# An attention and mixture kernel on eight cores: other places for the normalization of the first chunk, for the preparation of the x tiles, and for two gate units

## The chip, the cores and the metric

The kernel runs on one Trainium2 chip, on all 8 of its cores. Each core computes one of the eight batch items by itself; the cores exchange nothing. The metric is the device time in microseconds of the slowest core. The kernel before took 597.14 us (median of three runs, 596.95 to 597.57).

## The reference

For one batch item, x has 2048 rows and 1024 columns. The reference computes

```
xn   = (x - mean(x)) / sqrt(var(x) + 1e-5)                 # per row
q, k, v = split(xn @ w_qkv)                                # 16 heads of 64
q, k    = rotated by position, in every head type with the first bit
s    = softmax(q k^T / 8 + decay + causal) v @ w_o         # decay in half of the heads
gate = softmax(xn @ gate_w^T)                              # 8 experts
base = xn @ weight^T
lora = sum over experts of gate[e] * (xn @ U[e]^T) @ V[e]^T / 16
out  = x + s * silu(base + lora)
```

## The kernel before, in words

**Chunks, pairs and steps.** The 2048 query rows are cut into 4 chunks of 512 (c = 0 to 3), the keys into 16 tiles of 128. The 16 heads are handled as 8 pairs. A step (c, p, t) is one head pair p of one chunk against one key tile t; chunk c has 4c + 4 key tiles for each pair (causal), so the steps number 32, 64, 96 and 128 in the four chunks, 320 in all (`STEPS`). Steps 0 to 31 are chunk 0, 32 to 95 chunk 1, 96 to 191 chunk 2, 192 to 319 chunk 3. Pair m = 8c + p counts the pairs through.

**TensorE** takes steps two at a time. For an even step s it issues the scores of steps s+2 and s+3 (L583, and L589 for the decay), then a number of pieces of other matmuls ("filler", L492 and L493), then the products with the values (L609) and the softmax denominators (L628, L640) of steps s and s+1. The filler is a fixed list of units (`all_units`): the projections q, k and v of each chunk, and in chunk 3 the expert units: "g" (gate logits and low-rank part of one row tile, two short pieces), "f" (the dense expert product of one tile and half, nine pieces, the ninth of which needs the transposed gate tile `tgT`), "o" and "w" (output projection). `level_pieces` spreads the pieces over the steps, and the ends of some step pairs are moved to the end of a near gate unit (`GATE_ENDS`). The units write two banks of `psF` in turn: a unit may start only when VectorE has evicted the unit two before it.

**ScalarE** computes the exponentials of each step (L774), at t = 1 the logarithm of the previous pair's denominators (`log_den`), then their inverse (`inverse_den`), the inverse deviation of the x tiles (`inverse_deviation`, L693 and L696), the gate's exponential and the tanh of the dense expert.

**VectorE** works through a list that is ordered by step. It evicts the units of each step pair (a plain copy for v and half of q and k: L877, L882; four operations for a rotated q or k: L867, L868, L872, L875), copies the numerator of a finished pair out of PSUM at the pair's last step (`unload`, L947), multiplies it by the inverse denominators (`normalize`, L984), and prepares the x tiles 4 to 15 of the later chunks: `statistics` (L829 to L836), and three steps later `normalize_x` (L846). After that SyncE transposes the normalized tile by DMA (`transpose_x`) and loads the next x tile. The table `NORM_AT` gives for each tile the step of its statistics; deviation, normalization and transposition follow at that step + `NORM_LATER` = 3. Within one step VectorE's order is: statistics, ends of gate units, evictions, `normalize_x`, ends of rotated and expert units, reciprocals, spread, `normalize`, `unload`. ScalarE's `log_den` of a chunk 0 pair waits until `normalize` of the pair before is done, since both use the same tile `oc`.

The gate unit g(j) is evicted by VectorE (L887 to L891), its exponential is taken at a step `FINISH_AT`, four steps after its pieces end; then VectorE ends it (L924 to L930), SyncE transposes `tg` into `tgT` by DMA (L1172), and the ninth piece of f(j, 0) can start. In the kernel before g(0) is the unit ahead of the v units of chunk 3, and g(1) lies between f(0, 0) and f(0, 1), the first units of the steps of chunk 3.

Of the kernel before, what the change touches and what calls it, by code (L numbers as in the profile page):

```python
# [16 lines left out]
NT = 16  # L17
# [7 lines left out]
NC = 4  # L25
# [81 lines left out]
    return d  # L107


def proj_units(c):  # L110

    def v(i, half):
        return "v", 4 * c + i, half

    if c == 0:
        yield "q", c, 0
        yield "k", c, 0
        yield "q", c, 1
        yield "k", c, 1
        for i in range(4):  # L120
            yield v(i, 0)
        plain = [("q", c, 4), ("k", c, 4), ("q", c, 5), ("k", c, 5)] + [v(i, 1) for i in range(4)]
        rotary = [(kind, c, p) for p in (2, 3, 6, 7) for kind in ("q", "k")]
        for a, b in zip(rotary, plain):
            yield a
            yield b
    else:
        plain = [(kind, c, p) for p in (0, 1, 4, 5) for kind in ("q", "k")]
        rotary = [(kind, c, p) for p in (2, 3, 6, 7) for kind in ("q", "k")]
        for a, b in zip(plain, rotary):  # L130
            yield a
            yield b
        if c == NC - 1:
            yield "g", 0, 0
        for half in range(2):
            for i in range(4):
                yield v(i, half)


def out_units():  # L140

    for j in range(NT):
        both = 1 <= j <= 12
        yield "f", j, 0
        if j + 1 < NT:
            yield "g", j + 1, 0
        yield "f", j, 1
        if both:
            yield "o", j - 1, 0
            yield "o", j - 1, 1  # L150
    for j in range(12, NT):
        yield "w", j, 0
        yield "w", j, 1
# [20 lines left out]
NSTEP = 320  # L174
PAIR_PIECES = ((40, 40), (24, 24), (28, 22), (69, 69))
LEAST = 3
NORM_AT = {2: 4, 3: 5, 4: 6, 6: 7, 12: 8, 16: 9, 20: 10, 24: 11, 36: 12, 44: 13, 52: 14, 60: 15}
NORM_LATER = 3
PART_AT = {5: 12, 7: 13, 9: 14, 10: 15}


# [8 lines left out]
def direct_den(m):  # L190

    return m < NPAIR or m == LAST_PAIR
# [96 lines left out]

def normalize_t(m):  # L290

    return 3 if direct_den(m) else 5


def diag_before(c, p, t):
# [9 lines left out]
def build():  # L305
# [371 lines left out]
    def scalar_program(scalar):  # L677
# [89 lines left out]
        for s, (c, p, t) in enumerate(STEPS):  # L767
            pre = max(0, 128 * t - 512 * c)
            scalar.wait_ge(pe_sc, s + 1)
            if s >= NP:  # L770
                scalar.wait_ge(pe_av, s - NP + 1)
            src = psS[:, 1024 * (s % 2):1024 * (s % 2) + 1024].rearrange("p (k q) -> p k q", k=2)
            dst = P[:, 1024 * (s % NP):1024 * (s % NP) + 1024].rearrange("p (k q) -> p k q", k=2)
            scalar.activation(dst[:, :, pre:512], src[:, :, pre:512], AF.Exp,  # L774
                              bias=-M0, scale=0.125).then_inc(a_exp, 1)
            if t == 1 and s > 1 and not reciprocal_on_dve(NPAIR * c + p - 1):
                log_den(NPAIR * c + p - 1)
            if t == inverse_t(c) and s > 3 and not reciprocal_on_dve(NPAIR * c + p - 1):
                inverse_den(NPAIR * c + p - 1)
            if s - NORM_LATER in NORM_AT:  # L780
                inverse_deviation(NORM_AT[s - NORM_LATER])
            while gates < NT and FINISH_AT[UNIT_AT["g", gates, 0]] <= s:
                gate_exp(gates)
                gates += 1
            while handled < SIDE_BY[s]:
                next(side)
                handled += 1
            if s == NSTEP - 7:
                scalar.activation(gst[:, 3:4], onec[:], AF.Ln, bias=0.0, scale=1.0)
# [7 lines left out]
    def vector_program(vector):  # L797
# [238 lines left out]
        finished = handled = FIRST_UNITS  # L1036
        gates = 0
        for s, (c, p, t) in enumerate(STEPS):
            if s in NORM_AT:
                statistics(NORM_AT[s])  # L1040
            while gates < NT and FINISH_AT[UNIT_AT["g", gates, 0]] <= s:
                finish("g", gates, 0)
                gates += 1
            while handled < min(UNITS_BY[s], NUNIT - 2):
                evict(handled, *todo[handled])
                handled += 1
            if s - NORM_LATER in NORM_AT:
                normalize_x(NORM_AT[s - NORM_LATER])
            while finished < handled and (todo[finished][0] == "g"
                                          or FINISH_AT.get(finished, 0) <= s):  # L1050
                if todo[finished][0] != "g":
                    finish(*todo[finished])
                finished += 1
            if t in INV_AT and reciprocal_on_dve(NPAIR * c + p - 1) and s > 3:
                reciprocals(NPAIR * c + p - 1, INV_AT.index(t))
            if t == SPREAD_T and s > 3 and not direct_den(NPAIR * c + p - 1):
                spread_inverse(NPAIR * c + p - 1)
            if s > 3 and t == normalize_t(NPAIR * c + p - 1):
                normalize(NPAIR * c + p - 1)
            if t == 4 * c + 3 and s < NSTEP - 1:  # L1060
                unload(NPAIR * c + p)
# [78 lines left out]
    def sync_program(sync):  # L1140
        def load_x(i):
            sync.dma_start(x_stage(i), x_t[i]).then_inc(d_x[i % 4], 16)

        def transpose_x(i):
            sync.wait_ge(v_xn, i + 1)
            lo = (i // 4) * 4096
            dst = xnT[:, lo:lo + 4096].rearrange("p (d n) -> p d n", n=512)
            sync.dma_start(dst[:, :, (i % 4) * 128:(i % 4) * 128 + 128], xn_stage(i),
                           transpose=True).then_inc(d_tr[i], 16)
            if i + 4 < NT:  # L1150
                load_x(i + 4)

        def load_res(j):
            if j >= 2:
                sync.wait_ge(d_st[j % 2], 32 * (j // 2))
            sync.dma_start(res_buf(j), x_t[j]).then_inc(d_res[j % 2], 16)

        def after(kind, i, k):
            if kind in ("q", "k") and pair_is_rope(k):
                ri = rope_index(i, k, kind == "k")  # L1160
                if ri % 8 == 7 and i + 1 < NC:
                    sync.wait_ge(v_u, ri + 1)
                    sync.wait_ge(v_fill, UNIT_AT[kind, i, k] + 1)
                    sync.dma_start(trig[:], c_trig[:, (i + 1) * 2 * CW:(i + 2) * 2 * CW]).then_inc(d_trig, 16)
            elif kind == "f" and k == 0 and i < 12:
                sync.wait_ge(pe_fill, UNIT_AT["v", NT - 1, 1] + 1)
                load_res(i)
            elif kind == "g":
                sync.wait_ge(v_tg, i + 1)
                if i >= 2:  # L1170
                    sync.wait_ge(pe_fill, UNIT_AT["f", i - 2, 1] + 1)
                sync.dma_start(tgT[:, (i % 2) * ER:(i % 2) * ER + ER],  # L1172
                               tg[:, (i % 2) * ER:(i % 2) * ER + ER],
                               transpose=True).then_inc(d_tg[i % 2], 16)
                if i in PART_AT:
                    j = PART_AT[i]
                    sync.wait_ge(pe_fill, UNIT_AT["f", 3 if j < 14 else 7, 1] + 1)
                    sync.dma_start(part_buf(j), x_t[j]).then_inc(d_part[j - 12], 16)
            elif kind == "o":
                sync.wait_ge(v_out, 2 * i + k + 1)  # L1180
                sync.dma_start(y_t[i][:, 512 * k:512 * k + 512],
                               res_buf(i)[:, 512 * k:512 * k + 512]).then_inc(d_st[i % 2], 16)

        todo = list(all_units())
        for i in range(4):
            load_x(i)
        sync.wait_ge(d_wv[0], 16)
        for i in range(4, 8):
            sync.wait_ge(v_xn, i - 3)
            load_x(i)  # L1190
        handled = 0
        for s, (c, p, t) in enumerate(STEPS):
            if s - NORM_LATER in NORM_AT:
                transpose_x(NORM_AT[s - NORM_LATER])
            while handled < UNITS_BY[s]:
                after(*todo[handled])
                handled += 1
        while handled < NUNIT:
            after(*todo[handled])
            handled += 1  # L1200
        for n, (i, k) in enumerate(FINAL_POOL):
            sync.wait_ge(p_out, n + 1)
            sync.dma_start(y_t[i][:, 512 * k:512 * k + 512],
                           part_buf(i)[:, 512 * k:512 * k + 512]).then_inc(d_st[i % 2], 16)
        sync.wait_ge(d_st[0], 16 * NT)
        sync.wait_ge(d_st[1], 16 * NT)
# [30 lines left out]
```

## Time and profile before

The profiled execution took 600.07 us; its span, from the first to the last instruction of the slowest core (core 1), was 598.5 us.

| | busy us | share of the span |
|---|---|---|
| PE (matmul) | 537.4 | 90% |
| PEld (weight load) | 244.3 | 41% |
| DVE (VectorE) | 352.8 | 59% |
| ACT (ScalarE) | 326.2 | 55% |
| POOL (GpSimd) | 75.9 | 13% |

The chain of work that ended last is 74% PE, 11% DVE, 8% issue, 4% ACT and 2% DMA. Busy time is a mean over stages; a wait counts only where the engine that waits carries the chain. "PEclk" is the clock that TensorE was granted, as a share of 2.4 GHz. The eight cores differ: their spans run from 588.3 to 598.5 us, and the mean granted clock from 0.993 to 0.971.

### The profile page before, as it was taken

What the parts mean: (1) busy time and instruction counts of PE and PEld (TensorE: products, weight loads), DVE (VectorE), ACT (ScalarE), POOL (GpSimd) and SP (SyncE); (2) the same over time, 40 slices, a digit from 0 to 9 for tenths busy, and PEclk for the clock granted to TensorE, in tenths of its full rate; (3) what the DMA queues carried; (4) which work ended last, traced back from release to release, by engine and by line L of the source; (5) the groups of instructions that cost most, each with busy time, mean ns of one, the idle gap of its engine ahead of it and who ended that gap; (6) DMA issues with size and microseconds to landing.
All of it is one profiled execution on the core that took longest, in us unless ns stands there. A gap on an engine that the chain in (4) does not pass through costs nothing.

```text
span 598.5 us, 23015 instructions; the slowest of 8 cores (588.3 to 598.5 us)
## 1 busy us (share of the span) xinstructions
PE 537.4 (90%) x9220; PEld 244.3 (41%) x9220; DVE 352.8 (59%) x741; ACT 326.2 (55%) x460; POOL 75.9 (13%) x166
## 2 busy tenths in 40 slices
PE   1897988889989899999998997999999999999993
PEld 1443333334434344434443443444444444444341
DVE  6547767674576763444454335565757576575667
ACT  2213222223566577777777777565766575665750
POOL 2211111111111111011312210001010100101014
PEclk9988898899999999999999999899999999999998
DMA  8999542212001000000716301122333243211003
GB/s 193 170 214 188 117 121 55 54 55 73 3 20 38 20 19 3 3 3 2 125 22 91 55 2 40 58 75 76 110 105 102 88 130 111 74 38 42 4 3 142
DMA packets 29483, 42.54 MB, mean 71 GB/s; under 512 B 16946, under 2 KB 17074, under 8 KB 29124
## 3 DMA queue, kind: packets, MB, share of 16 engines
q1 hardware_dynamic: 24448, 28.84, 16.3%
q0 software_dynamic: 4032, 11.03, 11.6%
q8 instruction: 76, 1.25, 0.8%
q10 hardware_dynamic: 900, 1.21, 0.7%
q14 instruction: 27, 0.22, 0.1%
HBM read 40.03 MB, written 8.39 MB: 81 GB/s over the span
## 4 chain that ended last, share of the span: by engine, by line
PE 74%; DVE 11%; issue 8%; ACT 4%; DMA 2%; DVEq 1%; ACTq 0%; SPq 0%
PE psF L492 43%; PE psS L583 11%; PE psO L609 9%; PE psS L589 4%; PE psO L640 4%; ACT P L774 3%; DVE rot L867 1%; PE psO L628 1%; DVE VA L846 1%; DVE stats L829 1%; DVE QO L984 1%; DMA QO<-x 1%; DMA tgT<-tg 1%; DVE stats L830 1%; ACT oc L760 1%
## 5 line engine op out<-in xcount | busy, mean ns | idle before, releaser
L774 ACT ACTIVATE P<-psS 128x1024 bf16<-128x1024 f32 (+1 forms) x320 | 272.1, 893 | 143.0 <-PE psS L583 74.2
L492 PE MATMUL psF<-xnT,wqk 128*32 128x512 bf16 x1536 | 130.2, 395 | 13.3 <-DVE QO L877 6.1
L493 PE MATMUL psF<-xnT,wqk 128*32 128x512 bf16 x512 | 129.7, 395 | 0.0
L1118 POOL TENSOR_SCALAR_AFFINE_SELECT P<-P 128x256 bf16<-128x256 bf16 x128 | 52.9, 426 | 483.7 <-ACT P L774 483.6
L583 PE MATMUL psS<-QO,KT 64*128 64x512 bf16 (+3 forms) x640 | 103.9, 354 | 9.8 <-ACT P L774 9.5
L609 PE MATMUL psO<-P,VA 128*32 128x512 bf16 (+3 forms) x1272 | 88.6, 354 | 4.0 <-DVE oc L947 3.8
L492 PEld LDWEIGHTS psF<-xnT,wqk 128*32 128x32 bf16 x1536 | 49.2, 99 | 80.1 <-issue 42.3
L492 PE MATMUL psF<-wv,xnT 128*32 128x512 bf16 x768 | 63.3, 387 | 3.0 <-DVE KT L877 3.0
L492 PE MATMUL psF<-wqk,xnT 128*32 128x512 bf16 x768 | 64.5, 380 | 0.9 <-DVE wv L896 0.9
L493 PE MATMUL psF<-wqk,xnT 128*32 128x512 bf16 x256 | 64.1, 380 | 0.0
L493 PE MATMUL psF<-wv,xnT 128*32 128x512 bf16 x256 | 63.1, 387 | 0.0
L492 PE MATMUL psF<-wqk,QO 128*32 128x512 bf16 x732 | 60.1, 380 | 0.6 <-DVE QO L992 0.6
L493 PE MATMUL psF<-wqk,QO 128*32 128x512 bf16 x244 | 59.8, 380 | 0.0
L589 PE MATMUL psS<-ramp,onex 64*128 64x512 bf16 (+3 forms) x320 | 55.0, 347 | 0.0
L583 PEld LDWEIGHTS psS<-QO,KT 64*128 64x128 bf16 x640 | 27.5, 94 | 64.9 <-issue 59.6
L882 DVE CAST VA<-psF 128x512 bf16<-128x512 f32 x32 | 22.1, 691 | 52.3 <-PE psF L493 52.2
L867 DVE TENSOR_TENSOR rot<-psF,trig 128x512 bf16<-128x512 f32 x32 | 22.1, 690 | 52.1 <-PE psF L493 52.0
L640 PE MATMUL psO<-P,ones 128*32 128x256 bf16 (+1 forms) x996 | 52.5, 269 | 0.0
L609 PEld LDWEIGHTS psO<-P,VA 128*32 128x32 bf16 x1272 | 35.1, 98 | 38.4 <-issue 10.0
L493 PEld LDWEIGHTS psF<-xnT,wqk 128*32 128x32 bf16 x512 | 44.9, 99 | 0.0
L492 PEld LDWEIGHTS psF<-wv,xnT 128*32 128x32 bf16 x768 | 24.4, 97 | 34.2 <-issue 12.7
L492 PEld LDWEIGHTS psF<-wqk,xnT 128*32 128x32 bf16 x768 | 23.7, 96 | 34.3 <-issue 14.6
(114 smaller groups left out, 659.3 us busy)
## 6 DMA issues: line engine op xcount, KB each, us to landing
wv<-x SPq DMA_DIRECT2D x12, 512.0 KB, 3.8
y<-wv SPq DMA_DIRECT2D x24, 256.0 KB, 2.0
QO<-x SPq DMA_DIRECT2D x8, 512.0 KB, 5.0
KT<-x SPq DMA_DIRECT2D x8, 512.0 KB, 6.5
wqk<-w_qk POOLq DMA_DIRECT2D x8, 512.0 KB, 22.3
wv<-w_v POOLq DMA_DIRECT2D x2, 1024.0 KB, 24.8
wqk<-w_ffT POOLq DMA_DIRECT2D x8, 256.0 KB, 7.3
wqk<-w_o POOLq DMA_DIRECT2D x8, 256.0 KB, 6.8
```

The source lines that it names most:

```text
L492: tensor.matmul(out[lo:lo + 32, :], weights[:, lo:lo + 32], moving, start=start, stop=stop)
L493: return tensor.matmul(out[96:128, :], weights[:, 96:128], moving, start=start, stop=stop)
L583: mm = tensor.matmul(psS[:, lo + pre:lo + 512], KT[rows, kt:kt + 128], QO[rows, q + pre:q + 512], start=True, stop=not decay)
L589: mm = tensor.matmul(psS[:, lo + pre:lo + 512], onex[rows, 128 * (p // 2):128 * (p // 2) + 128], ramp[rows, x + pre:x + 512], start=False, ...
L609: tensor.matmul(home[64 * k + e:64 * k + e + 32, pre:512], v_weights(t, p, k)[:, e:e + 32], P[:, lo + pre:lo + 512], start=(t == 0 or s == ...
L628: mm = tensor.matmul(home[64 * k + e:64 * k + e + 32, 512 + pre:1024], ones64[:, e:e + 32], P[:, lo + pre:lo + 512], start=(t == 0 or s == ...
L640: mm = tensor.matmul(psO[rows, 512 + skip:768], ones64[:, 0:32], P[:, lo + skip:lo + 256], start=t == 0, stop=t == 4 * c + 2 * h + 1)
L760: scalar.activation(oc[:, 512:1024].rearrange("p (h q) -> p h q", h=2), dn[:].rearrange("p (u q) -> p u q", u=1).broadcast_to([128, 2, 256 ...
L774: scalar.activation(dst[:, :, pre:512], src[:, :, pre:512], AF.Exp, bias=-M0, scale=0.125).then_inc(a_exp, 1)
L867: vector.tensor_tensor(u, src, trig[:, CW:2 * CW], ALU.mult).then_inc(v_u, 1)
L882: vector.tensor_copy(VA[:, lo:lo + 512], src).then_inc(v_fill, 1)
L1118: gpsimd.affine_select(blk, blk, pattern=[[0, 2], [1, 128]], base=0, channel_multiplier=-1, compare_op=ALU.is_ge, fill=0.0).then_inc(p_mas ...
```

## The change

`normalize` of a chunk 0 pair goes from t = 3 to t = 1 of the next pair. The one table of the x tiles becomes three (statistics, deviation on ScalarE, normalization on VectorE with the transposition on SyncE). `normalize_x` is now the first thing in its step, ahead of the statistics and the evictions. g(0) goes behind v(15, 0) and g(1) behind v(13, 1), both among the v units of chunk 3, which are computed in the steps of chunk 2.

```
@@ proj_units
-        if c == NC - 1:
-            yield "g", 0, 0
         for half in range(2):
             for i in range(4):
                 yield v(i, half)
+                if c == NC - 1 and (half, i) in GATES_EARLY:      # GATES_EARLY = ((0, 3), (1, 1))
+                    yield "g", GATES_EARLY.index((half, i)), 0
@@ out_units
-        if j + 1 < NT:
+        if 1 <= j < NT - 1:
             yield "g", j + 1, 0
@@ tables
-NORM_AT = {2: 4, 3: 5, 4: 6, 6: 7, 12: 8, 16: 9, 20: 10, 24: 11, 36: 12, 44: 13, 52: 14, 60: 15}
-NORM_LATER = 3
+STAT_AT = {2: 4, 4: 5, 6: 6, 7: 7, 12: 8, 16: 9, 20: 10, 24: 11, 36: 12, 44: 13, 52: 14, 60: 15}
+DEV_AT = {5: 4, 7: 5, 9: 6, 11: 7, 15: 8, 19: 9, 23: 10, 27: 11, 41: 12, 49: 13, 57: 14, 65: 15}
+XN_AT = {4: 4, 6: 5, 8: 6, 10: 7, 14: 8, 18: 9, 22: 10, 26: 11, 42: 12, 50: 13, 58: 14, 66: 15}
@@ normalize_t
-    return 3 if direct_den(m) else 5
+    return 1 if direct_den(m) else 5
@@ scalar_program
-            if s - NORM_LATER in NORM_AT:
-                inverse_deviation(NORM_AT[s - NORM_LATER])
+            if s in DEV_AT:
+                inverse_deviation(DEV_AT[s])
@@ vector_program
-            if s in NORM_AT:
-                statistics(NORM_AT[s])
+            if s in XN_AT:
+                normalize_x(XN_AT[s])
+            if s in STAT_AT:
+                statistics(STAT_AT[s])
...
-            if s - NORM_LATER in NORM_AT:
-                normalize_x(NORM_AT[s - NORM_LATER])
@@ sync_program
-            if s - NORM_LATER in NORM_AT:
-                transpose_x(NORM_AT[s - NORM_LATER])
+            if s in XN_AT:
+                transpose_x(XN_AT[s])
```

## Rows read from the trace of the kernel before

**Rows 1.** Span and mean granted clock of each core.
```profile
core 1: 598.5 us, clock 0.971
...
core 3: 589.1 us, clock 0.993
```

**Rows 2.** PE's waits, 20 to 165 us: total, times, longest.
```profile
PE psF L492 <- DVE QO L877: 6.1, 2, 3.1
PE psF L492 <- DVE KT L877: 3.0, 1, 3.0
...
PE psF L492 <- DVE QO L868: 2.3, 1, 2.3
PE psF L492 <- DVE VA L882: 2.1, 1, 2.1
PE psF L492 <- DVE KT L868: 1.4, 1, 1.4
```

**Rows 3.** Busy us of PE, PEld, DVE, ACT, POOL by stretch; clock, DMA, GB/s.
```profile
37.00:50.00 13.00, 11.94 (x180) 5.59 (x184) 6.79 (x16) 3.81 (x6) 2.40 (x6) 0.85 1.02 215
...
95.00:110.00 15.00, 12.05 (x174) 4.99 (x168) 8.99 (x19) 4.12 (x8) 1.58 (x4) 0.77 0.20 54
...
370.00:390.00 20.00, 15.60 (x289) 7.61 (x281) 10.37 (x25) 9.18 (x13) 1.82 (x4) 0.91 0.16 52
390.00:480.00 90.00, 89.00 (x1672) 41.54 (x1664) 57.39 (x125) 55.97 (x74) 4.73 (x12) 1.00 0.29 94
```

**Rows 4.** Timeline of DVE, 95 to 109 us: start, duration, line, operation.
```profile
97.52 0.81 DVE L846 TENSOR_SCALAR VA<-QO,mvv 128x1024 bf16<-128x1024 f32 x1
98.24 0.68 DVE L984 TENSOR_TENSOR QO<-oc 128x512 bf16<-128x512 f32 x1
99.03 0.69 DVE L947 COPY oc<-psO 128x512 f32<-128x512 f32 x1
99.64 0.69 DVE L829 BATCH_NORM_STATS2 stats<-QO 128x6 f32<-128x512 f32 x1
...
101.50 0.69 DVE L877 CAST QO<-psF 128x512 bf16<-128x512 f32 x1
...
108.93 0.69 DVE L877 CAST KT<-psF 128x512 bf16<-128x512 f32 x1 [4.63 <-PE psF L493]
```

**Rows 5.** Timeline of PE at 102 us.
```profile
102.34 0.61 PE L492 MATMUL psF<-xnT,wqk 128*32 128x512 bf16 x3 [2.95 <-DVE QO L877]
```

**Rows 6.** Timeline of DVE, 54 to 58 us.
```profile
54.87 0.69 DVE L947 COPY oc<-psO 128x512 f32<-128x512 f32 x1
...
57.35 0.69 DVE L877 CAST QO<-psF 128x512 bf16<-128x512 f32 x1
```

**Rows 7.** Timeline of ACT and PE at the start of chunk 1.
```profile
153.70 0.60 ACT L747 ACTIVATE oc<-psO 128x512 f32<-128x512 f32 x1 [4.27 <-DVE QO L984]
...
156.79 0.34 PE L583 MATMUL psS<-QO,KT 64*128 64x384 bf16 x2 [1.04 <-ACT P L774]
```

**Rows 8.** Timeline of ACT in chunk 1 at 174 us.
```profile
174.79 0.20 ACT L693 ACTIVATE mvv<-mvv 128x1 f32<-128x1 f32 x1 [3.63 <-DVE mvv L836]
```

**Rows 9.** PE's waits, 165 to 360 us.
```profile
PE psO L609 <- DVE oc L947: 3.6, 5, 1.8
```

**Rows 10.** Timeline of DVE and PE in chunk 2, 317 to 322 us.
```profile
317.33 0.69 DVE L867 TENSOR_TENSOR rot<-psF,trig 128x512 bf16<-128x512 f32 x1 [2.79 <-PE psF L493]
...
319.42 0.29 DVE L887 COPY gu<-psF 128x136 f32<-128x136 f32 x1
...
320.26 0.69 DVE L947 COPY oc<-psO 128x512 f32<-128x512 f32 x1
...
321.10 0.61 PE L609 MATMUL psO<-P,VA 128*32 128x512 bf16 x8 [1.79 <-DVE oc L947]
```

**Rows 11.** Timeline of DVE and PE at the start of chunk 3.
```profile
371.44 0.16 DVE L924 TENSOR_REDUCE gst<-gu 128x1 f32<-128x8 f32 x1
...
375.12 0.61 PE L492 MATMUL psF<-wvl,tgT 128*32 128x512 bf16 x3 [4.24 <-DMA tgT<-tg]
```

More of the change, by code:

```diff
@@ L107, in prep_weights @@
     return d
+GATES_EARLY = ((0, 3), (1, 1))
 def proj_units(c):
```

## The prediction, made before the result was known

> **What bounds the kernel now.** I began with the spans and clocks of the cores [rows 1]. The program is the same on all of them, yet core 1 needs 598.5 us at a mean clock of 0.971 and core 3 only 589.1 us at 0.993. The slowest core sets the time, so two things have to be followed: what holds TensorE on every core, and what the clock adds on some. The busy times by stretch [rows 3] say where TensorE is the bound and nothing else: in 390 to 480 us it works 89.00 of 90 us at clock 1.00, and there nothing can be won by waits. In chunk 0 it is otherwise: in 95 to 110 us PE is busy 12.05 of 15 us, and the granted clock is 0.77, a mean of the full and the half rate. The list of PE's waits in that stage [rows 2] names one engine for all of it: VectorE's evictions. Six holds of 1.4 to 3.1 us make 6.1 + 3.0 + 2.3 + 2.1 + 1.4 = 14.9 us. Last I read the timelines at the holds to see what VectorE did when its eviction was wanted.
>
> The pattern is the same in each: it is the first eviction of a new head pair that is late. At 97.52 us [rows 4] VectorE takes, one behind the other, `normalize_x` (0.72 to the next start), `normalize` of the pair before the last (0.79), `unload` (0.61), and the statistics of the next x tile (99.64 to 101.50, 1.86); only then comes the eviction at 101.50 that frees the bank, and PE, idle for 2.95, starts at 102.34 [rows 5], 0.84 after the eviction's start. Its matmuls then run at the low rate (0.61 for a group that takes 0.39 to 0.40 at full rate). After this, VectorE itself idles 4.63 us before 108.93 [rows 4]: the work is not too much, it stands in one heap.
>
> **Chunk 0: `normalize` to t = 1, `normalize_x` to the start of the pair's third step.** Both leave the heap. What remains between a pair's last eviction and the next pair's first one is unload and statistics, 0.61 + 1.86 = 2.47 instead of 3.98. At steps 16, 20 and 24 (tiles 9, 10, 11) each hold shrinks by 0.79 + 0.72 = 1.5: 2.95 to about 1.45, 2.3 to 0.8, 3.0 to 1.5, together 4.5. At step 12 no `normalize_x` stood in the heap: 0.8. At step 4 the heap was statistics, unload, statistics (unload 54.87, eviction only 57.35 [rows 6]); one of the two statistics leaves, 1.86, and `normalize_x` of tile 4 enters with 0.72: 1.15 won. At step 6 a statistics and a `normalize_x` now stand together ahead of an eviction: I charge 0.4. At step 8 the leaving 0.79 and the entering 0.72 cancel. Sum for chunk 0: 4.5 + 0.8 + 1.15 - 0.4 = 6.0 us. What the two pay at their new place, 0.6 + 0.72 = 1.3 to 1.4 between the first and second step pair, is covered by idle time such as the 4.63; if the pair has three rotated units the cover is thinner, and up to 1 us a pair is given back in three pairs (the lower bound of this term is 3, the upper is 7.5, when also the half-microsecond charges vanish).
>
> The moves add two waits. `normalize` at t = 1 waits for ScalarE's inverse of the same pair, which stands behind the exponentials of t = 1 and `log_den`. VectorE comes there only after the evictions of the step pair, some 4 us of filler later, while `log_den` can start as soon as the previous pair's denominators end: today it waits for `normalize`, up to 4.27 [rows 7], and that wait goes. `normalize_x` waits for the deviation, which ScalarE issues one step later in its own list; it runs up to a step pair ahead, so I cost it at nothing. Only at step 4 is it really last (log, inverse, two small ones behind the end of the pair's values, about 1.5 us against unload's 0.6), and that is inside the 1.15 by less than its rounding. Bounds: 0, and 3.63 for one tile, the longest wait of ScalarE for a deviation that the trace has [rows 8]. SyncE's queue: the transpositions and the x loads behind them move with `normalize_x`, by 5 us earlier or more for most; none is needed until the q unit of the next chunk. The transposition of tile 4 and the load behind it now meet the last weight loads (DMA share 1.02 in 37 to 50 us [rows 3]); bounds 0 and 1 us, I take 0.
>
> **Start of chunk 1.** PE's 1.04 before the scores at 156.79 is an exponential that stands behind `log_den` at 153.70, which stood 4.27 waiting for `normalize` [rows 7]. With that gone `log_den` is earlier by the 0.8 between the end of the values and 153.70: 0.8 won, bounds 0 and 1.04.
>
> **Chunk 1, tiles 12 to 15.** ScalarE stops 3.63 us at 174.79 for a deviation whose statistics VectorE has not done [rows 8], and the exponentials behind it are late. Deviation at t = 1 of the next pair ends that. But behind it the same VectorE chain is next: PE waits for the unload too, 3.6 us in five places, of which the longest, 1.8, is that of chunk 2 below, so the others have 0.45 each [rows 9]. In that chain the statistics, evictions, `normalize_x` and unload follow each other, and only `normalize_x`, 0.72, leaves it. For tiles 13 and 15 I take 0.72, for tile 14 the whole 0.45: 1.9 us. Upper bound 5.0, if the 3.63 of tile 13 and the 0.45 holds all went; lower bound 0.5, if the deviation (two operations, 0.4 us with their gap) at t = 1, where ScalarE also has log and inverse, holds exponentials. I charge 0.5 for that over the chunk. Net 1.4.
>
> **Gate 0 in chunk 2.** At 319.42 VectorE evicts g(0) ahead of an unload (320.26) for which PE sits idle 1.79 [rows 10]. The gate's 0.84 leaves this place: 0.8 won. At the new places, behind v(15, 0) and v(13, 1), the eviction is a plain copy of 0.6 instead of a rotation of 2.1 (317.33 to 319.42), and PE has scores and filler before it wants the bank; cost 0, bound 0.8.
>
> **Gate 1 out of chunk 3's first steps.** f(1, 0) stops PE for 4.24 at 375.12, because g(1) was computed four steps before: its last part starts at 371.44 and the transposed tile is there only 3.7 us later [rows 11]. Behind it the clock is 0.91 over 20 us [rows 3], 1.7 to 1.8 us of TensorE time lost at a stage where PE is the bound. With g(1) ended some ten steps earlier both go: 4.2 + 1.7 = 5.9 us, on every core. Next behind it is nothing that the rows show as late: ScalarE and VectorE both idle in the hold. Bounds: 3.5 (a part is given to exponentials with the tanh among them) and 5.9.
>
> **The clock.** Core 1 is 9.4 us behind core 3 [rows 1]. About 2 of that is the stage from 37 to 50 us (0.85 of 13 us [rows 3]), which no wait precedes and which stays. The other 7.4 are low-rate stretches after chunk 0's long holds. The holds shorten to 1.5 or less except at step 4 (about 2.0). The 1.4 hold on core 1 was not followed by a fall, so I let three quarters of it vanish: 5.5. Bounds 0 and 7.4.
>
> A rule that would speak against a denser TensorE: by the Trainium skill, "TensorE: Matmul & The Clock Gate", Part 1, a current limit brings all of a die to 13/16 of the clock once three of its cores run dense matmuls. The 0.85 of rows 3 contains such a level, but 89.00 busy us of 90 at 1.00 in the same rows disagree with it for work that lasts; it is a rival below with little chance.
>
> **Sum.** On the profiled execution: 600.07 - 6.0 - 0.8 - 1.4 - 0.8 - 5.9 - 5.5 = 579.7 us. That execution stands 2.9 above the median of the runs, 597.14. I take most of this to be falls of the clock that a plain run has fewer of, hence partly counted in my 5.5, and go down by 1.2: 578.5 us.
>
> **Rivals.**
> *VectorE keeps holding PE.* In a pair with three rotated units VectorE needs 3 x 2.1 + 2 x 0.6 + 0.6 + 1.86 + 0.72 + 0.6 = 11.3 us, about PE's own pair. The holds then move rather than shrink, and the clock keeps falling on some cores: chunk 0 gives 3, the clock 0 to 2, the rest stands: 600.07 - 3 - 1 - 3.1 - 5.9, about 587 (584 to 592). For it: 8.99 DVE us in 15 with holds, much in the others. Against: 4.63 idle inside the pair. 0.25.
> *Only the gates work.* Chunk 0's holds come from something else that comes last: 600.07 - 5.9 - 0.8, 593; 592 to 595. Against: rows 4 have no gap. 0.04.
> *Slower: `normalize_x` at the head of its step.* VectorE is in order; if the deviation is late, all evictions of the step pair stand behind it, PE behind them and the next scores behind PE. With 3.63 a tile at 12 tiles, uncovered, 44 us are added to 578.5: about 622. It decides from 18.6 / 12 = 1.6 us a tile on. Against: ScalarE is ahead in rows 8 but for the statistics, which are now done a pair earlier. 0.04.
> *The clock limit.* If denser work kept all of chunk 0 at the 0.85 of 37 to 50 us [rows 3]: some 110 us of PE work x (1/0.85 - 1) = 19, so 598, no change. The 1.00 of 390 to 480 us contradicts it. 0.01. (It is what the skill's current limit would do here.)
> *More than the sum* (upper bounds of chunk 1 and of the clock): 571 to 574, 0.06.
>
> **How the numbers follow.** The forecast, 574 to 584, has 0.60. With most of the first rival the range is 573 to 590. A measurement of this kernel tells 0.2%, 1.2 us, from no change. Faster: 0.60 + 0.25 + 0.04 + 0.06, less 0.01 for rounding into no change: 0.94. Same 0.01, slower 0.05.
>
> **What would show it.** PE's waits for VectorE in chunk 0 fall from 14.9 to about 9 us, none above 2.1; `log_den` no longer waits for L984; the wait for L836 on ScalarE is gone in chunk 1; no unload wait beside tiles 13 to 15; no 4.24 wait for `tgT` and clock 1.00 there; the spread of the cores falls from 10 us to under 5. A clock below 0.9 in chunk 0 on several cores, or new waits of VectorE for L696, would make the prediction wrong.

## The result, and the profile after

The changed kernel takes 579.88 us (median of four runs, 579.44 to 581.05), the kernel before on the same chip 597.36 us (four runs, 596.95 to 599.38). The ratio is 0.9704, 95% interval 0.9677 to 0.973: 17.5 us faster. The forecast was 578.5 us. The profiled execution took 580.13 us, against the 579.7 of the sum made for it. In some executions of every kernel the cores of a die show a lower granted clock for long stretches and the whole takes some per cent more; all medians in this document are those of the other executions.

All lines of the kernel after are 4 higher than those of before (L492 is L496, L947 is L951). The page of the profile and the list of cores:

```profile
PE 527.5 (91%) x9220; PEld 241.7 (42%) x9220; DVE 352.5 (61%) x741; ACT 325.6 (56%) x460; POOL 75.1 (13%) x166
...
PE 75%; DVE 9%; issue 7%; ACT 6%; DMA 2%; DVEq 0%; ACTq 0%; SPq 0%
```

```profile
core 4: 578.5 us, clock 0.995
...
core 7: 575.8 us, clock 0.991
```

DVE's busy time is what it was (352.5 against 352.8): no work was removed. PE's went from 537.4 to 527.5, for the same 9220 matmuls: those 10 us are matmuls on core 1 that ran at the low rate. The cores now lie within 2.7 us (575.8 to 578.5), where they lay within 10.2 [rows 1]. That execution of the kernel before was a wide one: in the others timed beside the experiments its cores lie within 3.6 to 8.9 us.

PE's waits from 20 to 165 us on core 4, the slowest (total, times, longest), answer to [rows 2]:

```profile
PE psF L496 <- DVE QO L881: 3.5, 2, 2.1
PE psF L496 <- DVE KT L881: 2.4, 2, 1.4
PE psS L587 <- ACT P L778: 2.1, 4, 1.1
PE psO L613 <- DVE oc L951: 1.7, 1, 1.7
PE psF L496 <- DVE KT L872: 1.4, 1, 1.4
...
PE psF L496 <- DVE VA L886: 1.3, 1, 1.3
PE psF L496 <- DVE QO L872: 0.8, 1, 0.8
```

The psF holds of VectorE are 3.5 + 2.4 + 1.4 + 1.3 + 0.8 = 9.4 us (14.9 before), none above 2.1. (The L613 line is a wait for an unload in chunk 1, see below.) The heap of [rows 4] is shorter by two operations. The timeline of VectorE at one of the holds, and PE's start behind it (start, duration):

```profile
92.75 0.69 DVE L951 COPY oc<-psO 128x512 f32<-128x512 f32 x1
93.35 0.69 DVE L833 BATCH_NORM_STATS2 stats<-QO 128x6 f32<-128x512 f32 x1
...
95.21 0.69 DVE L881 CAST QO<-psF 128x512 bf16<-128x512 f32 x1
...
96.05 0.40 PE L496 MATMUL psF<-xnT,wqk 128*32 128x512 bf16 x3 [1.43 <-DVE QO L881]
```

Unload, statistics, eviction: 95.21 - 92.75 = 2.46 us, the 2.47 of the prediction, and the hold is 1.43 where 1.45 was said. The matmuls behind it take 0.40, the full rate; in [rows 5] they took 0.61. Busy time by stretch, to be held against [rows 3] (stretch, then PE, PEld, DVE, ACT, POOL, the clock, DMA share, GB/s):

```profile
95.00:110.00 15.00, 13.14 (x238) 6.36 (x240) 12.77 (x29) 4.53 (x10) 1.58 (x4) 1.00 0.27 55
...
370.00:390.00 20.00, 20.00 (x362) 8.99 (x353) 12.55 (x28) 13.72 (x17) 0.00 (x0) 1.00 0.24 74
```

In 95 to 110 us PE now executes 238 matmuls instead of 174, at clock 1.00 (2.4 GHz) instead of 0.77. In 370 to 390 us it has no idle time at all; the 4.24 wait for the transposed gate tile [rows 11] is gone, and with it the fall of the clock. By the Trainium skill, "TensorE: Matmul & The Clock Gate", Part 1, three dense cores of a die would have brought all its cores to 13/16; these two rows, from a kernel whose eight cores are all denser than before, stay at 1.00, so the trace disagrees with it for this work.

**By stage.** The exponentials on ScalarE (L778, one for each step) mark where the kernel stands. From the starts of the 1st, 9th, 33rd, 97th, 193rd and 241st of them, on cores whose clock does not fall in chunks 0 to 2 (before core 3, after core 5), in us. The 84.69 holds the fall at the 4.24 wait, which every core of the kernel before has:

| steps | before | after | change | predicted |
|---|---|---|---|---|
| 0 to 7 and 8 to 31 (chunk 0) | 22.47 + 79.14 | 21.38 + 74.56 | -5.67 | -6.0 |
| 32 to 95 (chunk 1) | 94.75 | 92.16 | -2.59 | -0.8 - 1.4 |
| 96 to 191 (chunk 2) | 118.60 | 119.18 | +0.58 | -0.8 |
| 192 to 239 (start of chunk 3) | 84.69 | 79.06 | -5.63 | -5.9 |
| 240 to 319 and the end | 153.16 | 153.31 | +0.15 | 0 |

That is 13.2 us on any core. The slowest core of before (core 1) stood 9.2 us above core 3 in the sum of these stages, and that is the clock: 2.9 in steps 0 to 7 and 6.5 in steps 8 to 31. On the slowest core of after (core 4) the clock falls nowhere in these stages, so all 9.2 are gone. But core 4 stands 0.8 above core 5, of which 0.7 is a stop of PE at 314.62 us (its clock is 1.00 there, and the wait has no engine as releaser). So the cores' differences give 8.4. Against that, core 4 begins late: its first exponential starts at 38.04 us, core 1's before at 36.5, which gives back 1.5. 13.2 + 8.4 - 1.5 = 20.1, and the spans say 598.5 - 578.5 = 20.0.

### The profile page after: what moved, and what is told of

It is laid out like the page before. It is cut to its first block, busy times and chain, and to the rows that moved or that the text cites. A ratio compares the mean times of both kernels' runs of the same rounds, so it can differ in the third digit from the quotient of the medians.

```text
span 578.5 us, 23015 instructions; the slowest of 8 cores (575.8 to 578.5 us)
## 1 busy us (share of the span) xinstructions
PE 527.5 (91%) x9220; PEld 241.7 (42%) x9220; DVE 352.5 (61%) x741; ACT 325.6 (56%) x460; POOL 75.1 (13%) x166
## 3 DMA queue, kind: packets, MB, share of 16 engines
q8 instruction: 76, 1.25, 0.9%
## 4 chain that ended last, share of the span: by engine, by line
PE 75%; DVE 9%; issue 7%; ACT 6%; DMA 2%; DVEq 0%; ACTq 0%; SPq 0%
PE psF L496 44%; PE psS L587 11%; PE psO L613 9%; PE psS L593 4%; PE psO L644 4%; ACT P L778 3%; DMA QO<-x 1%; PE psO L632 1%; DVE oc L951 1%; ACT oc L764 1%; DVE rot L871 1%; DVE stats L833 1%; DVE stats L834 1%; PE psF L497 1%; DVE VA L850 1%
## 5 line engine op out<-in xcount | busy, mean ns | idle before, releaser
L778 ACT ACTIVATE P<-psS 128x1024 bf16<-128x1024 f32 (+1 forms) x320 | 271.9, 893 | 151.0 <-PE psS L587 81.7
L496 PE MATMUL psF<-xnT,wqk 128*32 128x512 bf16 x1536 | 126.6, 386 | 8.3 <-DVE QO L881 3.5
L497 PE MATMUL psF<-xnT,wqk 128*32 128x512 bf16 x512 | 126.1, 387 | 0.0
L587 PE MATMUL psS<-QO,KT 64*128 64x512 bf16 (+3 forms) x640 | 102.3, 350 | 7.6 <-ACT P L778 7.2
L613 PE MATMUL psO<-P,VA 128*32 128x512 bf16 (+3 forms) x1272 | 87.0, 348 | 5.8 <-DVE oc L951 5.3
L496 PEld LDWEIGHTS psF<-xnT,wqk 128*32 128x32 bf16 x1536 | 48.5, 97 | 72.3 <-issue 34.5
L496 PE MATMUL psF<-wv,xnT 128*32 128x512 bf16 x768 | 63.2, 386 | 2.4 <-DVE KT L881 2.4
L496 PE MATMUL psF<-wqk,xnT 128*32 128x512 bf16 x768 | 64.5, 380 | 0.9 <-DVE wv L900 0.9
L496 PE MATMUL psF<-wqk,QO 128*32 128x512 bf16 x732 | 60.1, 380 | 0.6 <-DVE QO L996 0.6
L613 PEld LDWEIGHTS psO<-P,VA 128*32 128x32 bf16 x1272 | 34.6, 97 | 39.0 <-issue 10.2
L497 PEld LDWEIGHTS psF<-xnT,wqk 128*32 128x32 bf16 x512 | 44.1, 97 | 0.0
L496 PEld LDWEIGHTS psF<-wv,xnT 128*32 128x32 bf16 x768 | 24.4, 97 | 34.3 <-issue 12.6
L496 PEld LDWEIGHTS psF<-wqk,xnT 128*32 128x32 bf16 x768 | 23.7, 96 | 33.7 <-issue 13.9
```

What stands on the lines that cost most here:

```text
L496: tensor.matmul(out[lo:lo + 32, :], weights[:, lo:lo + 32], moving, start=start, stop=stop)
L497: return tensor.matmul(out[96:128, :], weights[:, 96:128], moving, start=start, stop=stop)
L587: mm = tensor.matmul(psS[:, lo + pre:lo + 512], KT[rows, kt:kt + 128], QO[rows, q + pre:q + 512], start=True, stop=not decay)
L613: tensor.matmul(home[64 * k + e:64 * k + e + 32, pre:512], v_weights(t, p, k)[:, e:e + 32], P[:, lo + pre:lo + 512], start=(t == 0 or s == ...
```

## The experiments

Ten runs follow, nine other kernels and the changed one once more, all timed against the kernel before on the same chip. The theory behind the first three is that of the prediction: three independent repairs that add. The rival is that one of them does the work and the others are idle edits.

**One part alone: `normalize` at t = 1** (kernel before with this line):

```
-    return 3 if direct_den(m) else 5
+    return 1 if direct_den(m) else 5
```

> The kernel before with one edit: normalize of a chunk 0 pair at t = 1 instead of t = 3. Theory (the heap): 0.79 us leave VectorE's heap at steps 8, 12, 16, 20 and 24, so each hold of PE there shrinks by 0.79, about 3.9 us in chunk 0, and the exponentials at the start of chunk 1 come 0.8 us earlier; ScalarE no longer waits for L984. On a core whose clock did not fall before that is 4.7 us; the longest holds left are 3.1 (step 4) and 2.2, so the clock still falls on some cores, less often: time 588 to 593. Rival (something behind the heap comes last): the holds of steps 16 to 24 keep 2.9 us, time 595 to 598.

Measured: 591.94 us, ratio 0.9911 (0.9869 to 0.9953). Chunk 0 took 22.47 + 75.40 on core 0, 3.74 less than before. The holds of steps 16, 20 and 24 are 2.15, 1.52 and 2.16 instead of 2.94, 2.32 and 2.95 on core 3: 0.8 each, what the one operation that left takes up. At step 8 the whole hold of 1.19 is gone, more than the 0.79 that left, and at step 6 one that no term had grew from 0.41 to 1.01.

Chunk 1 took 93.72 on core 0, 1.03 less (the wait of [rows 7] at its start). On the seven other cores it took 94.73 to 94.87, no less than before, since the clock fell there, behind waits for exponentials that the kernel before has too. On core 4, one such wait and the stretch behind it:

```profile
165.35 0.39 PE L583 MATMUL psS<-QO,KT 64*128 64x512 bf16 x2 [1.23 <-ACT P L774]
...
167.40:171.00 3.60, 3.60 (x40) 1.05 (x32) 0.91 (x2) 1.72 (x3) 0.00 (x0) 0.53 0.40 77
```

A hold of 2.15 still brings the clock down too, on four cores at step 16 and on seven at step 24. On core 5, PE at step 24 and the stretch behind it:

```profile
123.36 0.40 PE L492 MATMUL psF<-wv,xnT 128*32 128x512 bf16 x3 [2.15 <-DVE KT L877]
...
123.30:130.00 6.70, 6.64 (x88) 2.87 (x92) 3.19 (x7) 1.73 (x2) 0.81 (x2) 0.75 0.44 112
```

The clock's mean is 0.75 in the 6.7 us behind it: PE is busy nearly all the time and does 88 matmuls.

**One part alone: the tables of the x tiles**, `normalize` still at t = 3 and the gates where they were:

```
-NORM_AT = {2: 4, 3: 5, ...}; NORM_LATER = 3
+STAT_AT = ..., DEV_AT = ..., XN_AT = ...        # as in the change, with their users on the three engines
```

> The kernel before with one edit: the three tables for statistics, deviation and normalization of the x tiles. Theory (the heap): 0.72 less at steps 16, 20 and 24, 1.15 less at step 4, but 0.72 more at step 8 and 0.4 more at step 6, where normalize still stands too: 2.2 us in chunk 0; in chunk 1 1.0 to 1.6 us. On a core without falls of the clock 3.2 to 3.8 us, the clock falls still often behind holds of 2.2 us and more: time 590 to 595. Rival (the two moves help only together, each floor is the other's work): less than 1 us in chunk 0, time 595 to 598.

Measured: 594.88 us, ratio 0.9965 (0.9932 to 0.9998). Chunk 1 gave 1.55 (93.20), on all eight cores. Chunk 0 gave 0.83 (21.38 + 79.40) and not the 2.2 that were expected: the rival, less than 1 us there because the two moves help only together, is what came. Steps 16 to 24 did shrink (2.22, 1.60, 2.23), but at step 8 a hold grew from 1.19 to 3.40 on core 7, and to 2.31 on core 5, where PE had stopped for 0.94 already. The timeline of VectorE and PE on core 5:

```profile
65.82 0.69 DVE L951 COPY oc<-psO 128x512 f32<-128x512 f32 x1
67.62 0.81 DVE L850 TENSOR_SCALAR VA<-KT,mvv 128x1024 bf16<-128x1024 f32 x1 [1.11 <-ACT mvv L700]
68.35 0.68 DVE L871 TENSOR_TENSOR rot<-psF,trig 128x512 bf16<-128x512 f32 x1
68.95 0.68 DVE L872 TENSOR_TENSOR KT<-psF,trig 128x512 bf16<-128x512 f32 x1
```

```profile
69.78 0.40 PE L496 MATMUL psF<-xnT,wqk 128*32 128x512 bf16 x3 [2.31 <-DVE KT L872]
```

`normalize_x`, now at the head of its step, waits 1.11 for the deviation, with all evictions behind it. ScalarE is late because its `log_den` still stands behind `normalize` at t = 3. This is the mechanism of the rival "`normalize_x` at the head of its step", real but at one tile. With `normalize` at t = 1 it goes: alone the two moves give 3.74 and 0.83 in chunk 0, together 5.67, so 1.1 belongs to neither. Most of it is this hold: 1.19 before, none with `normalize` alone, 3.40 with the tables alone, 1.35 with both.

**One part alone: the two gate units:**

```
+                if c == NC - 1 and (half, i) in GATES_EARLY:
+                    yield "g", GATES_EARLY.index((half, i)), 0
...
-        if j + 1 < NT:
+        if 1 <= j < NT - 1:
```

> The kernel before with one edit: g(0) behind v(15, 0) and g(1) behind v(13, 1). Theory: chunk 3's first steps gain 5.6 us on every core (the hold of 4.2 and the fall of the clock behind it), chunk 2 gains 0.84 at step 156 and loses 1.35 behind steps 170 and 178, where the step pairs 172 and 180 keep one piece of filler each: net 5.1 us. Chunk 0's holds and falls of the clock stay, so the spread of the cores stays near 8 to 10 us: time 592 (590 to 594). Rival (the falls of the clock in chunk 0 are not bound to the holds there, the whole kernel's density decides): the spread shrinks below 4 us although chunk 0 is unchanged, time 584 to 588.

Measured: 592.68 us, ratio 0.9909 (0.9878 to 0.994). The start of chunk 3 gave 5.61 (79.08), chunk 2 took 0.58 more (119.18), the same two numbers as in the whole change. So the loss in chunk 2 comes from the gates, not from the tables. The cores lie within 4.6 to 8.2 us, less than the 8 to 10 that were expected but no less than in the kernel before.

**The three together.** Against the kernel before on their chip (597.42 us) the three won 5.5, 2.5 and 4.7 us alone, 12.7 in sum; the whole change wins 17.5. So each does work, and together they win more than their sum. In chunk 0 this is the 1.1 us above. The clock, which still falls in chunk 0 with each of the three alone, can account for the rest; that was not measured by itself.

**Where chunk 2's loss is.** By steps, before against after, the change gains 0.84 between steps 156 and 160 (the hold of [rows 10] fell from 1.79 to 0.93, as the 0.8 said), then falls back by 0.7 up to step 174 and a further 0.66 up to step 186: 1.36 lost. PE on core 5 of the kernel after in that stretch:

```profile
324.53 0.34 PE L587 MATMUL psS<-QO,KT 64*128 64x384 bf16 x2 [0.62 <-ACT P L778]
...
333.33 0.61 PE L613 MATMUL psO<-P,VA 128*32 128x512 bf16 x8 [0.30 <-DVE oc L951]
...
335.13 0.39 PE L587 MATMUL psS<-QO,KT 64*128 64x512 bf16 x2 [0.43 <-ACT P L778]
```

These are waits for exponentials and for an unload, not for the gate's eviction. Each stands behind a step pair with a single filler piece. `GATE_ENDS` rounds the end of a step pair to the end of a near gate unit, and the gates at their new places pull the split of the pieces with them: steps 170 and 172 had 5 and 4 pieces and now have 8 and 1, steps 178 and 180 had 4 and 3 and have 6 and 1. (The kernel before has one such pair, 6 and 1 at steps 154 and 156, beside g(0), and it is even now, 4 and 3. The gain there is still the gate's: VectorE's chain from the rotation to the unload took 2.93 us and takes 2.11.) The theory: with one piece between the scores and the values, PE reaches the next scores before ScalarE has emptied their bank. A fill of at least `LEAST` pieces puts it to the test (kernel after, behind the loop over `GATE_ENDS`):

```
+for s_ in range(STEP0[2], STEP0[3], 2):
+    if PIECES_BY[s_] - PIECES_BY[s_ - 1] < LEAST:
+        PIECES_BY[s_] = PIECES_BY[s_ + 1] = PIECES_BY[s_ - 1] + LEAST
```

> The changed kernel with one edit: in the steps of chunk 2 no step pair keeps fewer than 3 pieces of filler (steps 172 and 180 get 3 instead of 1, steps 174 and 182 less or as many). Theory (the short step pairs are what costs the 1.35 us in chunk 2: PE runs ahead of ScalarE and waits 0.62, 0.30 and 0.43): these waits go or shrink under 0.3 in sum, chunk 2 takes 118.0 to 118.4 us from step 96 to step 192 instead of 119.2, time 1.0 us under the changed kernel, about 578.9. Rival (the gate's own exponential on ScalarE and its eviction ahead of the unload cost it): the waits stay, time unchanged within 0.3 us.

Measured: 579.67 us, ratio 0.9693 (0.9657 to 0.9729). Chunk 2 took 118.31 on core 0, 0.87 less than after and 0.29 less than before. That is in the expected 118.0 to 118.4. The gain comes in two halves of 0.43, where steps 174 and 188 have two pieces less to do because steps 172 and 180 did them inside a wait. Not all waits went (core 0):

```profile
324.02 0.34 PE L590 MATMUL psS<-QO,KT 64*128 64x384 bf16 x2 [0.38 <-ACT P L781]
334.19 0.39 PE L590 MATMUL psS<-QO,KT 64*128 64x512 bf16 x2 [0.42 <-ACT P L781]
```

0.62 became 0.38, the unload's 0.30 is gone, 0.43 stayed as 0.42; under 0.3 in sum was expected and 0.80 remained. The split of the pieces is thus the cause of 0.87 of the 1.36 us. The other 0.49 stays open: this kernel still has 8 and 3 pieces where there were 5 and 4, and the gates' own evictions and exponentials stand there too. In the time of the whole kernel (579.67 us) 0.9 us can't be told from nothing here; the stage times carry it, 118.30 to 118.36 on six of the eight cores.

**The kernel after once more, beside three that move the statistics.** The theory: what still holds PE is VectorE's in-order chain of unload, statistics and eviction, so statistics placed in another step take 1.86 us out of each hold. The rival: they turn into another hold one step on.

> The changed kernel once more, as the measure for the three kernels beside it on this chip. All theories: stages as in its first profile (steps 0 to 32 in 96.0 us, 32 to 96 in 92.2, 96 to 192 in 119.2, 192 to 240 in 79.1 on cores without a fall of the clock), time 579 to 581. A fall of the clock in chunk 0 on some cores, if any, follows the hold of 2.06 us at step 4 and no other.

Measured: 580.25 us, ratio 0.9727 (0.9704 to 0.9751); the stages repeat to 0.1 us (21.38, 74.56, 92.16, 119.19, 79.08 on core 7). The hold of 2.06 at step 4, behind which the clock fell on four cores in the first profile, brings a fall on one core here.

Chunk 1, statistics two steps earlier, at t = 2:

```
-STAT_AT = {..., 36: 12, 44: 13, 52: 14, 60: 15}
+STAT_AT = {..., 34: 12, 42: 13, 50: 14, 58: 15}
```

> The changed kernel with one edit: the statistics of tiles 12 to 15 at t = 2 of their pairs (steps 34, 42, 50, 58) instead of t = 4. Theory (in chunk 1 VectorE's chain of spread, statistics, evictions and unload is the bound at the ends of the pairs of tiles 13 and 15, and the statistics' 1.87 us stand in it): the waits of PE for L951 of 1.66 and 1.69 us go, chunk 1 takes about 89 us instead of 92.2, time 3 us under the changed kernel. Rival (the rotated unit behind t = 2 now holds PE instead, the work only moves): half of it or less, chunk 1 91 to 92 us, new waits of PE for L872 in chunk 1.

Measured: 578.25 us, ratio 0.9683 (0.9654 to 0.9713). Chunk 1 took 90.53, 1.64 less than after. PE's waits from 150 to 200 us on core 5:

```profile
PE psO L613 <- DVE oc L951: 1.7, 2, 0.9
PE psS L587 <- ACT P L778: 0.8, 3, 0.3
```

The unload holds there were 1.66 and 1.69 in the kernel after. They halved to 0.9: the statistics had stood ahead of the unload, and evictions still do. The expected 3 us and chunk 1 of 89 us were missed: the gain is little more than half of it. But the rival is not the reason, for PE has no new wait for L872 there.

Chunk 0, statistics of tiles 8 to 11 in the second step of a pair and `normalize_x` in the fifth:

```
-STAT_AT = {..., 12: 8, 16: 9, 20: 10, 24: 11, ...}        # XN_AT: 14, 18, 22, 26
+STAT_AT = {..., 13: 8, 17: 9, 21: 10, 25: 11, ...}        # XN_AT: 16, 20, 24, 28
```

> The changed kernel with one edit in chunk 0: for tiles 8 to 11 the statistics go behind the evictions of the pair's first step pair (steps 13, 17, 21, 25) and normalize_x goes to the start of the next pair (steps 16, 20, 24, 28). Ahead of a pair's first eviction then stand unload and normalize_x, 1.3 us instead of 2.5, at step 12 unload alone. Theory (a hold is what the heap has over some 1.0 us: 1.44 at 2.47): the holds of steps 12 to 24 (1.27, 1.44, 0.81, 1.43 = 4.95) fall to 0.3 or less each, and PE's first step pair is not held by the 2.5 us now between the step pairs: chunk 0 about 4 us shorter, time 576. Rival (VectorE is full: 11 us of work a pair against PE's 11.2): the holds appear at the second step pair of each pair, at most 1 us is won.

Measured: 576.26 us, ratio 0.965 (0.9632 to 0.9668). Steps 8 to 31 took 71.02, 3.54 less than after. PE's waits for VectorE from 80 to 130 us on core 0:

```profile
PE psF L496 <- DVE KT L881: 0.7, 2, 0.3
PE psF L496 <- DVE QO L881: 0.3, 1, 0.3
PE psF L496 <- DVE KT L872: 0.2, 1, 0.2
```

The four holds of 1.26, 1.43, 0.81 and 1.43 are down to 0.3 and less. No new hold took their place, so the rival falls.

The start, statistics of tiles 4 and 5 two steps earlier:

```
-STAT_AT = {2: 4, 4: 5, ...}
+STAT_AT = {0: 4, 2: 5, ...}
```

> The changed kernel with one edit: statistics of tiles 4 and 5 at steps 0 and 2 instead of 2 and 4. Theory: the hold of 2.06 at step 4, where unload, normalize_x and statistics stand together, falls to about 0.3, 1.8 us won on every core; with no hold above 1.5 left in chunk 0 no core's clock falls there any more (before in 4 of 8 cores at 55 to 57 us), which is another 1.7 us on those: time 577.5 to 578.5. Rival (x tile 4 is not there at step 0): VectorE waits for its load ahead of the first evictions, a new hold of over 1 us, no gain. Rival on the clock (it falls by itself at about 56 us): the falls stay on about half of the cores though the hold is gone.

Measured: 579.72 us, ratio 0.9717 (0.9698 to 0.9736), nothing that could be told from the kernel after, where 577.5 to 578.5 was expected. The hold of 2.06 at step 4 fell to 0.2 on all cores. But the rival came on some: the x tile is not there yet, and VectorE waits for its load. On core 5:

```profile
44.66 0.69 DVE L833 BATCH_NORM_STATS2 stats<-QO 128x6 f32<-128x512 f32 x1 [2.43 <-DMA QO<-x]
```

PE is then held for 1.04, 1.67 and 1.47 us near 48 us on cores 0, 5 and 6. On others it stopped later for something else, on core 2 for longer than ever:

```profile
66.34 0.50 PE L587 MATMUL psS<-QO,KT 64*128 64x256 bf16 x3 [3.40 <-issue]
```

**All of them together**, with and without the early statistics (edits: as above, `least_pieces` in both):

> All edits that won, together, on the changed kernel: filler of at least 3 pieces in chunk 2, statistics of tiles 12 to 15 at t = 2, statistics and normalize_x of tiles 8 to 11 swapped, statistics of tiles 4 and 5 at steps 0 and 2. Theory (the gains lie at different holds, so they add): on cores without a fall of the clock 3.55 in chunk 0, 1.65 in chunk 1, 0.9 in chunk 2 under the changed kernel, with 0 to 1.5 more at the start of chunk 0: 6 to 7.5 us, time about 573.5. Rival (one move takes another's room, as normalize_x alone did): 4 to 5 us, time 575 to 576.

> The same without the early statistics of tiles 4 and 5, which stay at steps 2 and 4. Theory (with the hold at step 4 gone PE only runs into waits named issue at the same place, so the early statistics win nothing on most cores): time within 1 us of the kernel with them, about 574. Rival (the hold of 2.06 costs its length on all cores and a fall of the clock on some): 2 us slower than with them, about 575.5.

Measured on one chip, five rounds: 572.65 us, ratio 0.9603 (0.9575 to 0.9631), and without the early statistics 573.64 us, ratio 0.9613 (0.9592 to 0.9634); before 596.94. The stages of the second are 21.38, 71.02, 90.53, 118.32 and 79.08: each is the best single one, so these edits do add. The two can't be told from each other. Both beat the kernel before and the kernel after. In the first, a wait with the releaser "issue" decides the slowest core (core 2, 574.1 us; PE's waits, 20 to 165 us):

```profile
PE psS L590 <- issue: 3.7, 1, 3.7
PE psS L590 <- ACT P L781: 2.1, 4, 1.1
```

## Why the prediction came out as it did

**Chunk 0, 6.0 predicted, 5.67 found: right, and right in its larger parts.** Said were 1.5 off each of steps 16, 20 and 24 and 0.8 off step 12. Before (core 3) the holds of steps 4, 6, 8, 12, 16, 20 and 24 were 3.14, 0.41, 1.19, 2.06, 2.94, 2.32 and 2.95; after (core 4) they are 2.06, 1.02, 1.35, 1.26, 1.43, 0.81 and 1.43. So 1.5 three times, 0.8, 1.08 at step 4 (said 1.15), +0.6 at step 6 (said +0.4) and +0.16 at step 8 (said 0). The sum of the holds went from 15.0 to 9.4 us. The two small charges were right by luck. Step 6 was charged to statistics and `normalize_x` standing together; but the tables alone leave it at 0.41, and `normalize` alone brings the 1.01. At step 8 the term had 0.79 leave and 0.72 enter; alone, the first takes away 1.19 and the second adds 2.2. That the two moves add was assumed without a word; alone they give 4.57, and 1.1 comes from their meeting. One reading was too strong: the full list of PE's waits names ScalarE beside VectorE, 2.5 us for exponentials and 1.4 us for `xnT`, and of these 2.1 and 1.4 are still there.

**Start of chunk 1 and tiles 12 to 15, 0.8 + 1.4 predicted, 2.59 found.** `normalize` alone gave 1.03 of it (on the one core whose clock did not fall) and the tables alone 1.55, so both sizes hold. ScalarE's wait for VectorE's `normalize` is gone from its list (36 to 160 us), first before, then after:

```profile
ACT oc L747 <- DVE QO L984: 44.0, 7, 7.9
```

```profile
ACT oc L751 <- PE psO L632: 28.6, 8, 4.6
```

`log_den` now waits for PE's denominators and for nothing later. In 165 to 270 us the 8.8 us that ScalarE waited for statistics are gone as well. But "no unload wait beside tiles 13 to 15" was wrong in its detail. PE's waits for the unload in that stretch were three of 0.6 and less on core 1, 1.3 in sum; now the longest are

```profile
164.40 0.61 PE L613 MATMUL psO<-P,VA 128*32 128x512 bf16 x8 [1.66 <-DVE oc L951]
```

and one like it at 187.57 (1.69). The exponentials no longer stop PE in front of this chain, and the chain itself is the next thing late. The prediction named it as next but gave it 0.45 a place; moving the statistics won 1.64 more.

**Gate 0 in chunk 2, 0.8 off predicted, 0.58 more found: the step that failed.** It is the sentence "At the new places ... cost 0, bound 0.8". The first half held (1.79 became 0.93). What was costed at the new places was the eviction; but 1.36 us were lost there, more than the bound, and 0.87 of them by the split of the filler pieces that the gates moved. `GATE_ENDS` stood in the text as part of the kernel and in no term.

**Gate 1 out of chunk 3, 5.9 predicted, 5.63 found: right.** The 0.3 is not accounted for.

**The clock, 5.5 predicted, 9.2 found: mis-sized.** The direction was right (with the long holds the falls behind them went), the size too careful: besides the falls behind the holds of steps 12 to 24, the stage at 37 to 50 us went too, which the prediction kept with 2 us, and core 4 has no fall at step 4, where four other cores still have one. The link from hold to fall is looser than the term took it: the same hold brings a fall on some cores and none on others (last section). After, a level of 0.81 lasts 5 to 6 us near 32 us, on cores 4 to 7, instead of 15.2 us on cores 0 and 1. Why it is shorter no experiment tells; the two kernels run alike up to there, so it can differ from one execution to the next.

**The step from the profiled execution to the median, 1.2 off predicted:** it was 0.25 (580.13 to 579.88). The sum was 0.4 below its execution, the forecast 1.4 below the median. That the sum came so close is partly luck: the stages gave 1.7 less than said (1.4 of it in chunk 2), core 4 lost 0.8 more and began 1.5 late, and against these stand 3.7 too little for the clock.

**The rivals.** "VectorE keeps holding PE" did not come: with 12.77 busy us in 15 VectorE is nearly full and its holds shrink all the same. "The clock limit" did not come, "only the gates work" gives 592.68 as a kernel of its own, 12.8 above the changed one. The slower one came at one tile, and only without `normalize` at t = 1.

## What to carry to other kernels

In front of an in-order engine, ask of every operation between the last work that may be late and the first that must be early whether it has to stand there; each one that leaves takes about its duration off the hold (0.8, 0.7, 1.88 us here), until the heap is empty. Ask the same at the place where it goes: the hold at step 6 grew by 0.6 and that at step 8, in one of the halves, by 2.2. When a unit is moved in a list whose split is rounded to units, read the split again before costing the move at nothing, for it may move work at places that the diff does not name. And a hold costs more than its length where the clock falls behind it, so compare stages on cores without a fall first, and look for the falls core by core.

## What the runs showed of the hardware

**Where the clock falls.** The granted clock fell to 0.5 (1.2 GHz) at or behind waits of very different length, on some cores and not on others. Counted over all cores of one profiled execution of each kernel:

| wait of PE | us | fall on |
|---|---|---|
| `tgT`, start of chunk 3 (before, `normalize` alone, tables alone) | 4.24 to 4.52 | 24 of 24 |
| VectorE, step 4 (before, `normalize` alone, gates alone) | 3.14 | 10 of 24 |
| VectorE, steps 16 and 24 (before) | 2.95 | 8 of 16 |
| VectorE, steps 16 and 24 (`normalize` alone) | 2.16 | 11 of 16 |
| VectorE, step 4 (the seven profiles with the new tables and no early statistics) | 2.06 | 7 of 56 |
| VectorE, unload in chunk 2 (tables alone) | 1.79 | 1 of 8 |
| ScalarE, exponentials in chunk 1 (`normalize` alone) | 1.22 to 1.25 | 7 of 8 |
| ScalarE, exponentials in chunk 1 (before) | 1.23 to 1.27 | 1 of 8 |

Behind waits for VectorE of 1.71 us and less it never fell. So a long wait makes a fall likely, but the length alone does not decide: the same 1.2 us for exponentials brought one on one core of the kernel before and on seven with `normalize` alone. What does decide is not shown. Core 7 of the kernel after at 54.52 us, and the windows behind:

```profile
54.52 0.40 PE L496 MATMUL psF<-xnT,wqk 128*32 128x512 bf16 x3 [2.05 <-DVE QO L881]
```

```profile
53.00:56.00 3.00, 1.48 (x24) 0.90 (x28) 2.66 (x8) 0.41 (x2) 0.00 (x0) 0.88 1.05 191
56.00:59.50 3.50, 3.50 (x43) 0.98 (x36) 3.18 (x7) 1.73 (x2) 0.58 (x2) 0.61 1.11 168
59.50:70.00 10.50, 8.81 (x176) 4.29 (x172) 8.96 (x21) 2.74 (x8) 1.00 (x3) 1.00 0.84 179
```

PE is busy without a gap in the second window and does 43 matmuls in 3.5 us.

**PE waits for no engine.** A wait with the releaser "issue" of 1 us or more between 50 and 70 us stands on no core of the kernel before, nor of the two with only `normalize` or only the gates moved. It stands on two cores of the kernel after (1.76 and 1.27 us), on three with only the tables (up to 3.13), and with the early statistics on five, up to 3.40. Every kernel with the hold at step 4 shortened has it on at least one core. In that stretch the DMA engines are nearly full (shares of 0.84 to 1.11 above), and on core 2 with the early statistics a packet of 16 KB of an instruction queue stands from 63.85 to 64.94 us, 1.4 us before PE resumes at 66.34; on core 2 of the kernel after it stands from 62.35 to 63.54, again 1.4 before the resumption at 64.94. That PE waits there for its own instructions, which the long hold had given time to arrive, fits all of this; no run took the load off the DMA engines, so it is not shown. The same kind of stop, 0.38 us long, stands at 314.62 us on core 4 of the kernel after and costs that core 0.7 us.

**The start.** The first exponential came between 34.0 and 38.2 us, on different cores in different executions. In the profile of the changed kernel the core that began last is the slowest. In those of the later kernels it is mostly one with a fall of the clock or with a wait "issue".
